# First attention divided once per batch, its first batch projected beside the last pair, and the best-32 stage's order of work on TensorE

### What does this kernel compute?

```python
# first attention: 16 heads of 16, 256 queries, 4096 keys, for each of 2 batches
attn = softmax(einsum('bhqd,bhkd->bhqk', q, k) * scale)
x = x + einsum('bhqk,bhkd->bqhd', attn, v).reshape(B, Nq, Cq) @ Wo + bo
# fourth block: of 4096 scores a row keeps its best 32
scores = einsum('bthd,bghd->bhtg', Q, K) / sqrt(DH)
topv, topi = top_k(scores, 32)
attn = zeros_like(scores).at[bi, hi, ti, topi].set(softmax(topv))
c_t = einsum('btg,bgd->btd', attn.mean(axis=1), V)
...
# s4d: K is a sum of powers, applied along the tokens
K = 2.0 * einsum('dn,dnl->dl', dC, powers).real
```

### What was edited?

In the first attention the sums of a pair, denominators included, are copied to SBUF, and the division is done once per batch for eight pairs. The first batch's attention output is divided, transposed, projected and added while the last pair runs; the second batch follows alone at the end. The bias is added to x beforehand by GpSimd, Wo has a buffer of its own and is loaded early, and half of the first quarter of the first pair's keys is loaded through ScalarE's queue.

In the best-32 stage a quarter of the products for the s4d kernel matrix moves into the prepare stage, and the rest is spread one sixteenth per slot over the first three steps. TensorE's count of a tile comes in its second slot, after the slot's pieces; the quads of a group are spread two per step over four steps (the third group in three: 2, 4, 2), a quad is transposed one slot before ScalarE copies it, and multiplied one slot after. ScalarE's small steps for the sum of the best 32 come after its marking, spread over slots 1 to 3.

```diff
@@ -551,14 +551,15 @@
     nmax = sb("nmax", [P, 2, P])
-    ao = sb("ao", [P, NP_, 2, 2, D0])
+    sums = sb("sums", [P, NP_, 4, VW])
+    wo, bob = sb("wo", [P, 2, D]), sb("bob", [P, 1, D])
...
     fold = sb("fold", [P, VW])
-    rden = sb("rden", [P, 2, 2])
+    rden = sb("rden", [P, NP_, 4])
     s1, s2 = (sb(n, [P, 4, LA // 4, 32]) for n in ("s1", "s2"))
-    wo = pT[:, 2, :].rearrange("p (k n) -> p k n", k=2)
-    bo = pT[0:1, 3, 0:D]
-    aoc = pT[:, 0:2, :].rearrange("p a (t d) -> p (a t) d", t=2)
+    aoc = s1[:, :, :, :].rearrange("p i a g -> p i (a g)")
+    assert spot[0] <= LATER, spot[0]
@@ -664,6 +665,16 @@
         powers_made.up(pool.tensor_scalar(Bp[1][:, :, :, :], Bp[1][:, :, :, :], -1.0, 0.0, ALU.mult, ALU.add))
+        pool.wait_ge(*powers_made.at(1))
+        pool.wait_ge(*wo_in.at(32))
+        x_biased.up(pool.tensor_tensor(x[:, :, :], x[:, :, :], bob[:, :, :].to_broadcast([P, NT, D]), ALU.add))
+    def load_key_parts(queue, p, a, q):
+        cols = slice(q * 1024, (q + 1) * 1024)
+        n = 2 * p + a
+        for r0, kp, qp in STACK:
+            key_in[p % 2][q].up(queue.dma_start(ks[p % 2][HALF_P * a + r0:HALF_P * a + r0 + D0, cols].bitcast(F32),
+                                                k_parts_d[n * D0:(n + 1) * D0, kp, cols]), 16)
@@ -676,26 +687,22 @@
                 sp.wait_ge(*st_made.at(UNITS * (p - 2) + 8 * (q + 1)))
-            cols = slice(q * 1024, (q + 1) * 1024)
             for a in range(2):
-                n = 2 * p + a
...
+                load_key_parts(sp, p, a, q)
...
         load_queries(0)
-        for q in range(4):
+        load_key_parts(sp, 0, 0, 0)
+        for q in range(1, 4):
...
             load_keys(1, q)
+        wo_in.up(sp.dma_start(wo[:, :, :], halves("L0_xattn_Wo")), 16)
+        wo_in.up(sp.dma_start(bob[:, 0, :], row("L0_xattn_bo").to_broadcast([P, D])), 16)
...
                 load_keys(p, q)
-        sp.wait_ge(*pv_made.at(16 * NP_))
-        wo_in.up(sp.dma_start(wo, halves("L0_xattn_Wo")), 16)
-        wo_in.up(sp.dma_start(bo, row("L0_xattn_bo")), 16)
@@ -770,6 +777,25 @@
+        def turn_batch(b):
+            pe.wait_ge(*aoc_made.at(2 * b + 2))
+            for kt in range(2):
+                for qt in range(2):
+                    t = pe.transpose(bank[:, 1, (2 * kt + qt) * P:(2 * kt + qt + 1) * P], aoc[:, 2 * b + qt, kt * P:(kt + 1) * P], ident[:, :])
+            turned.up(t)
+        def project_batch(b):
+            pe.wait_ge(*wo_in.at(32))
+            pe.wait_ge(*xT_made.at(2 + b + 1))
+            if b:
+                pe.wait_ge(*x_added.at(2))
+            for i in (2 * b, 2 * b + 1):
+                for kt in range(2):
+                    t = pe.matmul(bank[:, 3, i % 2 * D:(i % 2 + 1) * D], xT[:, kt, i * P:(i + 1) * P], wo[:, kt, :],
+                                  start=(kt == 0), stop=(kt == 1))
+                proj_made.up(t)
@@ -782,17 +808,20 @@
                 weigh_half(16 * p + j)
+                if p == NP_ - 1 and j == 6:
+                    turn_batch(0)
+                if p == NP_ - 1 and j == 9:
+                    project_batch(0)
...
         add_quarters(NP_ - 1)
-        pe.wait_ge(*aoc_made.at(NT))
...
+        turn_batch(1)
+        project_batch(1)
...
         for j in range(2):
+            if j:
+                load_key_parts(act, 0, 1, 0)
@@ -817,7 +846,8 @@
         sum_out(NP_ - 1)
-        turn_scalar(1)
+        act.wait_ge(*turned.at(4))
+        xT_made.up(act.copy(xT[:, :, S:2 * S], bank[:, 1, :].rearrange("p (k n) -> p k n", k=2)))
@@ -838,18 +868,32 @@
-        def divide(p):
+        def take_sums(p):
             at = place[p, "sums"]
-            o = bank[:, 2 * (at % 2), 0:P].rearrange("p (a t k) -> p a t k", a=2, t=2)
             dve.wait_ge(*max_made.at(at + 1))
-            if p:
...
+            max_read.up(dve.tensor_copy(sums[:, p, :, :], bank[:, 2 * (at % 2), 0:P].rearrange("p (n k) -> p n k", n=4)[:, :, 0:VW]))
+        def divide(b):
+            pairs = slice(b * H0 // 2, (b + 1) * H0 // 2)
+            dve.wait_ge(*max_read.at(place[pairs.stop - 1, "sums"] + 1))
+            if b == 0:
+                dve.wait_ge(*powers_made.at(1))
+            den_made.up(dve.reciprocal(rden[:, pairs, :], sums[:, pairs, :, D0]))
+            dve.wait_ge(*den_made.at(b + 1))
+            for qt in range(2):
+                aoc_made.up(dve.tensor_tensor(
+                    aoc[:, 2 * b + qt, :].rearrange("p (h a d) -> p h a d", h=H0 // 2, a=2),
+                    sums[:, pairs, qt:4:2, 0:D0],
+                    rden[:, pairs, qt:4:2].rearrange("p h (a d) -> p h a d", d=1).to_broadcast([P, H0 // 2, 2, D0]), ALU.mult))
+        def add_batch(b):
+            if b == 0:
+                dve.wait_ge(*turned.at(3))
+                xT_made.up(dve.tensor_copy(xT[:, :, 0:S], bank[:, 1, :].rearrange("p (k n) -> p k n", k=2)))
+                dve.wait_ge(*x_biased.at(1))
+            dve.wait_ge(*proj_made.at(2 * b + 2))
+            for i in (2 * b, 2 * b + 1):
+                vec.do(dve.tensor_tensor(x[:, i, :], bank[:, 3, i % 2 * D:(i % 2 + 1) * D], x[:, i, :], ALU.add), x_added)
@@ -860,15 +904,15 @@
             elif u == "sums":
-                divide(p)
+                if p == NP_ - 2:
+                    divide(0)
+                take_sums(p)
+                if p == NP_ - 2:
+                    add_batch(0)
...
                 max_step(p, u)
-        dve.wait_ge(*max_read.at(len(passing)))
...
+        divide(1)
+        add_batch(1)
@@ -1316,6 +1360,26 @@
+    kst = [a.rearrange("p i d -> p (i d)").rearrange("p (a g) -> p a g", a=LA) for a in (xn[:, :, :], xT[:, :, :])]
+    K_made, K_copied, K_stored = flag("K_made"), flag("K_copied"), flag("K_stored")
+    def kernel_sixteenth(at, k_bank):
+        for i in range(4 * at, 4 * at + 4):
+            hs, g = slice(i // 32 * NSTATE, (i // 32 + 1) * NSTATE), i % 32
+            for c in range(2):
+                for q in range(4):
+                    m = pe.matmul(bank[32 * q:32 * q + LB, k_bank, i % 16 * LA:(i % 16 + 1) * LA],
+                                  Bp[c][hs, q, :, g], Ap[c][hs, q, :, g], start=(c == 0), stop=(c == 1))
+        if at % 4 == 3:
+            K_made.up(m)
+    def copy_kernel(n, k_bank):
+        act.wait_ge(*K_made.at(n + 1))
+        K_copied.up(act.copy(kst[n // 2][:, :, n % 2 * 16:n % 2 * 16 + 16].rearrange("p a g -> p g a"),
+                             bank[:, k_bank, :].rearrange("p (g a) -> p g a", a=LA)))
@@ -1343,6 +1407,9 @@
     def prep_tensor():
+        pe.wait_ge(*powers_made.at(1))
+        for at in range(4):
+            kernel_sixteenth(at, 2)
@@ -1356,6 +1423,7 @@
         turn_scalar(4)
+        copy_kernel(0, 2)
@@ -1443,13 +1509,19 @@
-    def quads(s):
...
+    quads = {}
+    for grp in range(NGRP - 1):
+        first = 4 * grp + 6
+        spots = [(first + j // 2, j % 2 * 2) for j in range(NQ)]
+        if grp == NGRP - 2:
+            spots = [(first, 0), (first, 2)] + [(first + 1, k) for k in range(4)] + [(first + 2, k) for k in range(2)]
+        for n, (s, k) in enumerate(spots):
+            quads[4 * s + k] = (grp, n)
+    K_FROM, K_BANK = 4, 7
@@ -1511,26 +1584,6 @@
     def best_tensor():
-        made = [0]
-        def kernel_share(n):
-            for at in range(4 * made[0], 4 * (made[0] + n)):
...
-            made[0] += n
@@ -1554,7 +1607,7 @@
                 pe.wait_ge(*over_in.at(t))
-            pe.wait_ge(*aT_made.at(sum(len(quads(s)) for s in range(t + 1))))
+            pe.wait_ge(*aT_made.at(total_turned.n))
@@ -1565,7 +1618,7 @@
                 pe.wait_ge(*aT_made.at(at))
-            pe.wait_ge(*over_in.at(min(NTL, 4 * grp + 6 + (n >= 2) + (n >= 5))))
+            pe.wait_ge(*over_in.at(over_summed.n))
@@ -1585,24 +1638,28 @@
         for k in range(4):
+            if k == 1:
+                pe.wait_ge(*K_copied.at(1))
...
         pe.wait_ge(*minus_made.at(1))
-        for s in range(NTL + 1):
...
+        for g in range(4 * (NTL + 1)):
+            s, k = g // 4, g % 4
+            for what in pieces_of(s, k):
+                piece(*what)
+            if s and k == (s < NTL):
+                sum_over(s - 1)
+            if g < 12:
+                if g % 4 == 0:
+                    pe.wait_ge(*K_copied.at(g // 4 + 1))
+                kernel_sixteenth(K_FROM + g, K_BANK)
+            if g - 1 in quads:
+                weigh_quad(*quads[g - 1])
+            if g in quads and g - 1 in quads:
+                turn_quad(*quads[g])
+            if g + 1 in quads and g not in quads:
+                turn_quad(*quads[g + 1])
@@ -1686,23 +1737,25 @@
                         exps(t, piece)
-                if 1 <= s <= NTL:
+                if 1 <= s < NTL:
+                    if k % 2:
+                        mark_below(s - 1, k - 1, 2)
+                    if k == 1:
+                        sum_best(s - 1)
+                    if k == 2:
+                        log_sum(s - 1)
+                    if k == 3:
```

(55 more changed lines are left out.)

### Where does the old version spend its time?

How to read it: one execution, slowest core, us unless ns; L and a number is a source line. 1 busy time by engine, 2 the same in 40 slices (tenths; PEclk the granted TensorE clock), 3 DMA queues, 4 the chain that set the end, 5 groups by cost and what they waited for, 6 DMA issues and landing times. The chain is left out here.

```text
span 1215.4 us, 20518 instructions
## 1 busy us (share of the span) xinstructions
PE 1000.4 (82%) x7528; PEld 604.3 (50%) x7528; DVE 833.3 (69%) x1814; ACT 629.8 (52%) x1019; POOL 255.5 (21%) x280
## 2 busy tenths in 40 slices
PE   6988679999999999967899978068777777896686
PEld 5877534444444444435755536043554545643454
DVE  5676699999999999314524456989748574356337
ACT  3433228878788788823221123089869687201121
POOL 1000388898000000000000020007343433000010
PEclk9998859999999999966679988566787778987888
DMA  6867633232323232001013245001452115750000
GB/s 194 296 240 259 210 83 83 74 81 73 84 74 82 73 80 69 2 15 48 22 44 104 65 123 142 1 5 53 119 162 61 53 39 160 213 169 1 0 1 18
DMA packets 99177, 111.67 MB, mean 92 GB/s; under 512 B 26643, under 2 KB 75588, under 8 KB 99076
## 3 DMA queue, kind: packets, MB, share of 16 engines
q1 hardware_dynamic: 96756, 109.57, 30.7%
q10 hardware_dynamic: 2320, 0.79, 0.3%
HBM read 80.82 MB, written 29.43 MB: 91 GB/s over the span
## 5 line engine op out<-in xcount | busy, mean ns | idle before, releaser
L806 ACT ACTIVATE pT<-bank 128x512 f32<-128x512 f32 x512 | 278.5, 597 | 92.4 <-PE bank L745 70.9
L827 DVE TENSOR_REDUCE rmax<-bank 128x2 f32<-128x1024 f32 x256 | 307.3, 1223 | 17.1 <-PE bank L713 16.1
L1547 PE MATMUL bank<-K1s,qs 97*128 97x512 f32 x256 | 136.8, 627 | 55.8 <-ACT below L1653 35.3
L757 PE MATMUL bank<-pT,V 128*17 128x256 f32 x2048 | 161.0, 386 | 4.7 <-ACT oT L812 4.5
L1810 POOL TENSOR_TENSOR total<-total,work 128x1024 f32<-128x1024 f32 x40 | 94.6, 2372 | 194.7 <-ACT work L1662 194.4
L745 PEld LDWEIGHTS bank<-qs,ks 49*128 49x128 f32 x1024 | 77.7, 186 | 113.1 <-ACT pT L806 100.1
L745 PE MATMUL bank<-qs,ks 49*128 49x256 f32 x1024 | 129.9, 332 | 2.5 <-ACT pT L806 0.5
L713 PE MATMUL bank<-ks,qs 49*128 49x512 f32 x512 | 110.6, 427 | 16.1 <-DMA ks<-k_parts_d 8.9
L1547 PEld LDWEIGHTS bank<-K1s,qs 97*128 97x128 f32 x256 | 60.8, 249 | 73.5 <-ACT below L1653 36.0
L1717 DVE MAX8 cand<-work 128x8 f32<-128x128 f32 x384 | 77.4, 279 | 0.0
L1662 ACT ACTIVATE work<-bank,ebias 128x1024 f32<-128x1024 f32 x48 | 53.7, 1121 | 30.8 <-PE bank L1550 30.7
(11 more groups left out here) (441 smaller groups left out, 1822.0 us busy)
## 6 DMA issues: line engine op xcount, KB each, us to landing
k_parts_d<-kparts SPq DMA_DIRECT2D x48, 512.0 KB, 3.5
ks<-k_parts_d SPq DMA_DIRECT2D x384, 64.0 KB, 2.2
K1s<-k_parts_d SPq DMA_DIRECT2D x96, 128.0 KB
cn<-in_ctx SPq DMA_DIRECT2D x32, 384.0 KB, 3.5
cx<-in_ctx SPq DMA_DIRECT2D x16, 384.0 KB
w<-in_L_ffn_w SPq DMA_DIRECT2D x32, 128.0 KB
w2e<-in_L_ffn_w SPq DMA_DIRECT2D x16, 128.0 KB
W<-in_L_xattn_W SPq DMA_DIRECT2D x2, 1024.0 KB, 7.3
```

The lines of the kernel that those rows point to most:

```text
L757: t = pe.matmul(bank[32 * c:32 * c + VW, 7, a * S:(a + 1) * S], V[:, b * NCH + 4 * g + c, h, :], pT[:, (at + 2 * (c // 2) + a) % 8, c % 2 ...
L806: p_made.up(act.activation(pT[:, at % 8, :], bank[:, 4 + at % 3, :], ACT.Exp))
L827: max_read.up(dve.tensor_reduce(rmax[p % 2][:, :, qt, c], bank[:, b0:b0 + 2, :], AX.X, ALU.max))
L1547: m = pe.matmul(bank[:, b0 + c, :], qs1[0:NROW1, b * H1 + h, q], K1s[h][0:NROW1, keys], start=True, stop=(what == "new"))
```

### What were the times without the change?

| | us |
|---|---|
| median of three runs | 1212.33 (1210.44 to 1215.5) |
| time of the profiled execution | 1216.62 |
| span of the profiled execution | 1215.4 |
| PE busy | 1000.4 (82%) |
| VectorE busy | 833.3 (69%) |
| ScalarE busy | 629.8 (52%) |
| GpSimd busy | 255.5 (21%) |

### What was expected?

It took VectorE and TensorE as nearly full in the first attention's loop, ScalarE as soon the limit in the best-32 stage. Terms -5 -4 -1 -6 -15 = -31 us gave 1181 us, 8 times in 10 between 1162 and 1202.

### Faster or slower?

Faster: a run takes 3.5% less time than it did.

The change makes the kernel faster: 1168.31 us against 1210.8 us, ratio 0.9649 (95% interval 0.9623 to 0.9674), some 42 us. The table divides the 50.8 us by stretches of the two traces. A step of the best-32 stage is one tile's turn, in four slots; a tile's threshold is the moment when VectorE has found it. In the rows PE is TensorE, DVE VectorE, ACT ScalarE and POOL GpSimd.

What follows compares the result with a forecast made beforehand.

Steps and rivals of the forecast that it cites:

- two terms of the first attention: First attention: the loop's cheaper copies, 4 us of a possible 10, and the split first key load, about 1 us.
- The mis-sized term: 15 us for the steps: Best-32 stage, later tiles: 15 us of VectorE's 60.1 us wait for TensorE's count goes; ScalarE soon becomes the limit.
- The reason given for it: Best-32 stage: quads turned one slot ahead, at most two per tile mostly, no longer hold the count; 15 us.
- Kernel matrix products, -6: Best-32 stage: a quarter of the products moves ahead, the rest thins out, shortening the 8.59 us count wait; -6 us.
- End of the first attention, -9.5: After the last weighted sums: only the second batch remains, an estimated 8 us of 17.5, so 9.5 us leave; net -5.
- The 4.5 us expected back in the last pair: First attention's last pair: the first batch's transposes and projections, about 5 us of TensorE, move in and cost 4.5 us.
- The loop of the first attention, -4: First attention's loop: reciprocal and four multiplications per pair, about 0.9 us, become one copy; 4 us of a possible 10.
- The split of the first key load, -1: Start of the first attention: splitting the first key load gives about 1 us.
- The strongest rival: Best-32 stage: quads' transposes stall TensorE's score pieces 3 us in eleven tiles, last pair 5 us longer; 1225 us; slower 0.05.

### Why was the prediction right, and which terms were wrong?

The forecast was 1181 us, 31 us faster; the kernel took 1168.31 us, 42 us faster. The direction and the main wait were right; that the sum came as near as it did is in part luck of errors that offset each other: two terms of the first attention, 5 us together, brought nothing, and that of the best-32 steps brought 18.5 us more than was forecast.

**The main cause.** In the best-32 stage eight groups of keys ("quads") per query tile of a batch are transposed on TensorE, copied by ScalarE and multiplied on TensorE. All go through one bank, and TensorE's order of instructions is fixed. Before, they came as 2, 3, 3, 0 per step (a step is one tile's turn, in four slots), the third's product directly behind its copy, and TensorE stood 32.1 us behind ScalarE's copies, 20.8 at transposes and 11.3 at products, and then supplied the next pieces of scores late. Spread two per step, each product a slot after its copy, they let ScalarE run nearly without a gap. With this spread and the order of ScalarE's small steps, and nothing else of the change, the kernel took 1177.32 us (ratio 0.9681), the steps, from the first tile's threshold to the last's, 193.4 us instead of 229.2, and TensorE stood 11.5 us behind the copies; the whole change has 195.7 us. The order of the small steps was not tried alone; with it and the quads also turned ahead the steps took 223.6 us, with it and only the count moved 219.2.

**TensorE's clock is at most a part of it.** Its granted clock over the steps rose from 0.78 to 0.87, and behind a wait of 2.71 us in the kernel before it was 0.55 for the next pieces (878.3 to 881.3 us), so a part of the gain may come through the clock. Here are two steps at a granted clock of 1.00 (the last number but two), one with three quads, from the kernel with only the count moved, and one from the kernel with the quads spread:

```profile
890.18:907.01 16.83, 12.03 (x61) 8.19 (x61) 11.05 (x50) 13.68 (x18) 9.46 (x5) 1.00 0.58 172
```

```profile
864.53:877.68 13.15, 10.38 (x50) 6.61 (x50) 10.94 (x50) 13.12 (x17) 9.54 (x4) 1.00 0.69 186
```

At the same clock the step with three quads is 3.7 us longer, and ScalarE, the fourth, idles 3.2 us in it against none. Three more such steps of the first kernel, at 0.83 to 0.91, took 18.0 to 19.9 us; whether their further 1 to 3 us are due to the clock no run separates.

**The mis-sized term: 15 us for the steps, 33.5 measured.** The forecast named the right wait, VectorE's 60.1 us for TensorE's count, and the right next limit, ScalarE, and then took a quarter of the 60.1 without working it out. The size stood in the trace: ScalarE waited 39.2 us in this stretch, and the change leaves its work as it is (189.5 us between the thresholds before, 187.6 after), so up to 39 us could go. After the change it waits 6.2 us. Busy times of the engines after, 817 to 857 us:

```profile
817.00:857.00 40.00, 32.92 (x124) 19.05 (x123) 35.16 (x162) 39.89 (x49) 20.41 (x9) 0.82 0.28 81
```

The fourth of them, 39.89 of 40 us, is ScalarE: there reordering has nothing to give, and gave nothing, as it was busy 39.91 us in a like stretch before. The gain lies in the later tiles, where it was busy 31.00 of 40 us and is now busy 39.25. The Trainium skill's page "Perfetto Trace Analysis", section "Identifying the Most-Contended Engine", takes the engine with the highest occupancy as the most contended one (for TensorE it goes by other measures than busy time). It agrees here: between the thresholds before, ScalarE was busy 189.5 us and VectorE, whose wait the forecast went by, 162.1.

**The reason given for it was half right.** The forecast said that quads "turned one slot ahead", at most two per tile, would no longer hold the count. The spread helped, as shown above. Turned ahead, the quads did hold it: with the spread quads turned ahead and the count left in its first slot the count waited 34.6 us for ScalarE's copies in the bank that both use, and the kernel took 1207.16 us; with the count also moved, 1183.98. Turning ahead was not what helped: without it, the count in its first slot, it was the 1177.32 us above.

**Kernel matrix products, -6: right.** The stretch from the prepare stage's norm to the first threshold fell by 7.1 us in the whole change, by 8.5 with the products alone; VectorE's wait for the first count fell from 8.59 to 1.02 us.

**End of the first attention, -9.5: right.** From the sums of the last pair to the next stage 18.1 us became 8.5, 9.6 less, as only the second batch is left there. The 4.5 us expected back in the last pair, where the first batch now goes, were 2.1: from the sums of the pair before it to those of the last, 16.42 us became 18.55, and ScalarE waited 3.6 us there instead of 1.1.

**The loop of the first attention, -4: wrong, nothing came.** The forecast hoped for part of the time that VectorE saves by copying a pair's sums instead of dividing them. From the first reduction to the sums of the last pair but one it took 359.9 us before and 360.1 after. VectorE's waits, before and after, between 170 and 500 us:

```profile
DVE rmax L827 <- PE bank L713: 11.3, 31, 0.9
```

```profile
DVE rmax L857 <- PE bank L720: 20.5, 31, 1.0
```

Fourteen divisions at about 0.9 us became copies of 0.23 us, about 9 us less work, and VectorE waits 9.2 us more for TensorE's scores. TensorE set the pace, though VectorE looked just as full (95.7 against 96.3 of 100 us busy, from 300 to 400 us): taking work off an engine was worth nothing while another one, just as full, fed it.

**The split of the first key load, -1: wrong.** From the first issue to the first score product it took 6.0 us before and 6.3 after. The timeline after:

```profile
142.00 1.96 ACTq L827 DMA_DIRECT2D ks<-ones  x2
...
143.99 1.39 ACTq L676 DMA_DIRECT2D ks<-k_parts_d  x3
...
148.28 1.22 PE L720 MATMUL bank<-ks,qs 49*128 49x512 f32 x4 [9.15 <-DMA ks<-k_parts_d]
```

ScalarE's queue first issues two rows of ones, 1.96 us, and is done with its three key loads 3.4 us after the first issue. On one queue it was about 3.7 us before: 0.7 us for the queries and six loads at 0.5 us. What was saved in issuing did not reach the first product. The Trainium skill's page "DMA: Bandwidth & Descriptors", section "Issuing engines are not separate DMA queues", says that loads issued from several engines interleave on the same 16 DMA engines; no run here shows more than that no time was saved.

**The strongest rival**, TensorE held by the quads' transposes behind the count, at 1225 us, did not come in this kernel. The nearest to it, the count held by quads turned ahead, is the 1207.16 us above, still a little faster than before (ratio 0.9933).

### What carries over to other kernels?

When two engines hand work back and forth in a fixed order, the gain of a reordering is bounded by the idle time of the fullest engine in that stretch, and not by the largest wait in it: here it was 31.6 of 39.7 us idle, where the largest wait was 60.1 us in all. Read that engine's waits and take most of them. Spread handovers so that no instruction comes right behind the one on another engine that feeds it, and before issuing something ahead, look whose buffer it holds meanwhile. Of two engines that are both 96% busy, find which one waits for the other before counting on either.

### What did the runs show that was not expected?

An untouched stage moved by up to 6 us between kernels. The attention stage behind the first one took 61.6 us in the kernel before and 55.5 in the one with the prepare and best-32 stages alone, with its own instructions unchanged. With the whole change it took 59.2. Busy times in a 20 us stretch of it, in the kernel before and in the one with 55.5 (the column behind the five busy times is the granted clock):

```profile
562.00:582.00 20.00, 17.34 (x127) 15.56 (x127) 12.34 (x16) 6.94 (x19) 0.00 (x0) 0.70 0.00 1
```

```profile
562.00:582.00 20.00, 15.82 (x133) 14.33 (x134) 13.61 (x19) 8.52 (x23) 0.00 (x0) 0.84 0.00 1
```

The granted clock was 0.70 and 0.84 there, a mix of the levels 1.2 and 2.4 GHz. Over the whole stage TensorE, its busiest engine, was busy 47.9 us in the one and 41.0 in the other, 6.9 us less, which covers the 6.1. Why the clock differed is open. Such a difference is larger than four of the prediction's five terms, so a term of a few us was taken from its own stretch of the trace, not from the time.
